# Cross attention and expert feed-forward: value products in key tiles four and one, shift rows and output transposes together behind key tile three

## The diff under test

The value products of key tiles 0 and 1 of a step stand in slot 3 of the same step, those of tiles 2 and 3 in slot 0 of the next one. The turning of the shift rows moves from behind slot 1 to place "a" of slot 2, and the output transposes stand right behind it. `normalize` comes in slot 3 ahead of the row maxima instead of behind them. The output projection `wout` moves from slot 1 to slot 0, place "b"; the statistics of its result are taken in slot 1 behind the row maxima. `pv_copy` moves from slot 1 to slot 0. `turn`, `xT` and `gate` keep their places.

```diff
-            if (u, place) == (1 if n else 2, "b") and n + 1 < STEPS:
+            if (u, place) == (2, "a") and n + 1 < STEPS:
                 ops.append(("shift", n + 1))
             if b + 1 < B:
                 ops += {(1, 3, "b"): [("turn", 2 * b + 2)], (3, 3, "a"): [("turn", 2 * b + 3)]}.get(at, [])
             if b:
-                ops += {(1, 0, "a"): [("oT", b - 1)], (1, 1, "a"): [("wout", b - 1)], (2, 0, "b"): [("xT", b - 1)],
+                ops += {(1, 0, "a"): [("oT", b - 1)], (1, 0, "b"): [("wout", b - 1)], (2, 0, "b"): [("xT", b - 1)],
                         (2, 3, "a"): [("gate", b - 1)]}.get(at, [])
...
-        VALUES_AT = {0: (0, 1), 1: (2, 3)}
-        TURN_AT = 3
+        TURN_AT = 2
...
# ScalarE
-                    if u == max(VALUES_AT) and n:
+                    if u == 0 and n:
                         pv_copy(n - 1)
...
# VectorE
                 if what == "wout":
                     residual(i)
-                    stats(1, i)
...
+                    if u == TURN_AT + 1 and n:
+                        normalize(n - 1)
                     if KT * n + u + LOOK < TILES:
                         row_max(*divmod(KT * n + u + LOOK, KT))
-                    if u == TURN_AT and n:
-                        normalize(n - 1)
+                    if (g, u) == (1, 1) and b:
+                        stats(1, b - 1)
...
# TensorE
-                    if u == TURN_AT and n:
-                        transpose_out(n - 1)
                     scores_free(n, u)
...
                         masked(n, u)
                     for op in misc_ops(n, u, "a"):
                         misc_op(*op)
-                    if u in VALUES_AT and n:
-                        values(n - 1, VALUES_AT[u])
+                    if u == TURN_AT and n:
+                        transpose_out(n - 1)
+                    if u == 0 and n:
+                        values(n - 1, (2, 3))
+                    if u == KT - 1:
+                        values(n, (0, 1))
                     for op in misc_ops(n, u, "b"):
                         misc_op(*op)
...
-            values(STEPS - 1, range(KT - 1))
-            values(STEPS - 1, [KT - 1])
+            values(STEPS - 1, (2, 3))
```

## The program it belongs to

```python
# x 4x256x128, ctx 4x512x128, 16 heads of 8, mask over keys; 8 experts of width 256, two per token, one shared
q = layernorm(x); k = v = ctx
energy = einsum("nqhd,nkhd->nhqk", q, k)
energy = where(mask == 0, -1e20, energy)
attn = softmax(energy / sqrt(8), axis=3)
x = x + einsum("nhqk,nkhd->nqhd", attn, v).reshape(N, Lq, 128) @ W_out.T + b_out
xt = layernorm(x)
scores = softmax(xt @ gate_w.T)                  # top 2 of 8 by scores + gate_bias
y = sum over e of mlp(xt, w1[e], w2[e], w3[e]) * combine[:, e]
x = x + y + mlp(xt, sw1, sw2, sw3)               # mlp = (silu(x w1') * (x w3')) w2'
```

## Where the time went without the edit

| | before |
|---|---|
| time, median of 3 runs | 217.73 us (217.61 to 217.99) |
| the profiled execution's own time | 217.62 us |
| its span | 215.8 us |
| TensorE (PE) busy | 200.4 us, 93% |
| VectorE (DVE) busy | 164.1 us, 76% |
| ScalarE (ACT) busy | 144.9 us, 67% |
| GpSimd (POOL) busy | 131.7 us, 61% |
| chain that ended last | PE 68%, DVE 21%, issue 4%, ACT 3%, DMA 2% |
| the 16 steps | about 25 to 133 us of the span |

### One profiled run, no edit

One profiled execution on the slowest core, in us unless ns is written; L12 is line 12 of the kernel. 1 busy time (PEld: TensorE's weight loads), 2 busy tenths in 40 slices (PEclk: granted clock), 3 DMA queues, 4 the chain that ended last, 5 costly groups with the idle time before them and its releaser, 6 DMA issues.

```text
span 215.8 us, 5605 instructions
## 1 busy us (share of the span) xinstructions
PE 200.4 (93%) x2166; PEld 126.3 (59%) x2166; DVE 164.1 (76%) x420; ACT 144.9 (67%) x181; POOL 131.7 (61%) x219
## 2 busy tenths in 40 slices
PE   1899899999999999999999999999989999999992
PEld 0564345454554544554544454788868888888871
DVE  4999988988798888987879901578986648667673
ACT  4772678888788797778886869469445445656541
POOL 6067996789797967936415800587804656567740
PEclk9999999999999999999999999999999999999998
DMA  6745993654008320040000003321004411422003
GB/s 195 224 99 95 284 332 127 173 98 173 3 28 235 93 90 3 0 125 6 0 3 3 0 6 103 121 49 49 2 6 147 166 53 28 142 83 66 0 0 97
DMA packets 14858, 18.91 MB, mean 88 GB/s; under 512 B 1456, under 2 KB 9456, under 8 KB 14832
## 3 DMA queue, kind: packets, MB, share of 16 engines
q1 hardware_dynamic: 14224, 18.17, 28.9%
q10 hardware_dynamic: 608, 0.39, 0.7%
HBM read 14.59 MB, written 0.56 MB: 70 GB/s over the span
## 4 chain that ended last, share of the span: by engine, by line
PE 68%; DVE 21%; issue 4%; ACT 3%; DMA 2%; POOL 0%; DVEq 0%; ACTq 0%
PE ps L1197 28%; PE ps L1182 15%; DVE junk L819 13%; PE ps L1116 8%; PE ps L1167 4%; PE ps L1153 4%; PE ps L1069 2%; DMA vN<-in_ctx 2%; PE ps L1061 2%; DVE g_p L983 1%; PE ps L1079 1%; DVE prob L978 1%; DVE k_st L983 1%; PE ps L1089 1%; PE ps L1073 1%
## 5 line engine op out<-in xcount | busy, mean ns | idle before, releaser
L819 DVE CUSTOM_DVE_ANT_0 junk<-ps,mask_b 128x512 bf16<-128x512 f32 x128 | 82.5, 687 | 12.2 <-PE ps L1116 11.8
L488 ACT ACTIVATE prob<-ps 128x1024 f32<-128x1024 f32 x64 | 65.5, 1026 | 21.8 <-PE ps L1167 21.7
L751 POOL TENSOR_TENSOR prob<-prob 128x512 f32<-128x512 f32 x32 | 44.6, 1412 | 38.2 <-ACT prob L506 28.5
L1116 PE MATMUL ps<-k_st,q_st 51*64 51x512 bf16 x256 | 42.9, 391 | 5.5 <-DVE rmax L819 0.8
L1197 PE MATMUL ps<-xn_p,w_p 128*128 128x512 f32 x168 | 42.8, 398 | 0.0
L1153 PE MATMUL ps<-q_st,k_st 51*64 51x256 bf16 x512 | 41.9, 278 | 0.0
L1197 PEld LDWEIGHTS ps<-xn_p,w_p 128*128 128x128 f32 x168 | 30.8, 188 | 6.9 <-issue 0.4
L1182 PE MATMUL ps<-prob,v_st 128*32 128x256 f32 x512 | 34.1, 385 | 0.2 <-ACT prob L488 0.2
L1116 PEld LDWEIGHTS ps<-k_st,q_st 51*64 51x64 bf16 x256 | 13.8, 104 | 25.7 <-issue 11.5
L506 ACT ACTIVATE prob<-ps 128x1024 f32<-128x1024 f32 x17 | 17.5, 1029 | 16.6 <-PE ps L1197 14.7
L1167 PE MATMUL ps<-mask_t,identb 64*64 64x512 bf16 x128 | 24.7, 377 | 0.0
(11 more groups left out here) (139 smaller groups left out, 334.5 us busy)
## 6 DMA issues: line engine op xcount, KB each, us to landing
prob<-comb_dram SPq DMA_DIRECT2D x16, 256.0 KB, 3.2
w_raw<-in_ffn SPq DMA_DIRECT2D x9, 384.0 KB, 3.5
k_st<-k_part SPq DMA_DIRECT2D x36, 64.0 KB
mask_i<-in_mask SPq DMA_DIRECT2D x4, 512.0 KB, 5.0
mask_ti<-in_maskT SPq DMA_DIRECT2D x4, 512.0 KB, 5.6
mask_s<-mask_t SPq DMA_DIRECT2D x8, 128.0 KB, 2.9
vN<-in_ctx SPq DMA_DIRECT2D x1, 768.0 KB, 8.7
kT<-in_ctxT SPq DMA_DIRECT2D x1, 512.0 KB, 8.8
```

Source lines behind the costliest of these rows:

```text
L488: nc.scalar.activation(prob[n % 2][:, u].rearrange("p j q -> p (j q)"), ps[:, bank:bank + 2, :].rearrange("p a q -> p (a q)"), ACT.Exp, sc ...
L751: G.tensor_tensor(own, own, cb[k % 3], ALU.mult).then_inc(scaled_ok, 1)
L819: V.tensor_tensor_reduce(out=junk[:, c, :], in0=ps[:, max_bank(n, w, c), :], in1=mask_b[:, QT * b + t, :], scale=1.0, scalar=LOWEST, op0=A ...
L1116: ins = T.matmul(ps[half:half + RG, max_bank(n, w, c), :], rows(q_st, b, c)[:, 2 * g + i, P * t + half:P * t + half + RG], rows(k_st, b, c ...
```

## Measured

The kernel now needs 2.8% more time.

The kernel after takes 224.02 us (223.86 to 224.16) against 217.84 beside it on the same chip: 1.0281 times as long, 95% interval 1.0266 to 1.0296. That is 6.2 us more. The forecast was 221.6, with 216.5 to 224.5 as the range, so the result lies 0.5 us inside its upper end.

A forecast was written before the change was run, and what follows sets the result against it. TensorE and VectorE were taken to bound the slots in turn. Minus 2.2, plus 4.4, 2 and 1.5 gave about 5.7 us more; with some taken off for unseen slack, the forecast was 221.6 us, range 216.5 to 224.5.

The forecast's parts named there:

- Two limits that take turns: In the 16 steps, TensorE bounds slots with value products (0.77 plus 1.00 us), VectorE those without (two row maxima, 1.3 us).
- Small products are no longer hidden: Six turns and two gate products in slot 3, 0.55 us each, now add to a full slot: plus 4.4 us.
- VectorE's statistics behind the projection: Residual statistics, at least 0.57 us a time, come between row maxima where VectorE sets the pace: some 2 us.
- Mask conversions and first statistics: At the end of slot 0 they find only 0.5 us of VectorE slack ahead of slots 1 and 2: 1 to 2 us.
- the turned pattern: VectorE bounds slots 1 and 2, TensorE 3 and 0; a step takes 6.62 us, gaining 2.2 us over 13 steps.
- slack not seen: An unspecified amount taken off the 5.7 us sum of losses, for slack the forecaster had not seen.
- The strongest rival named: VectorE catches up in slots 3 and 0, TensorE's 0.6 us idle per step mostly goes: near 213.5 us; faster 0.24.

## Review

### Why the prediction was right, and where it was off

**The main cause.** The kernel became 6.2 us slower (217.8 to 224.0), because the value products, 1.00 us of TensorE in each of two slots per step, moved into slot 3, next to small TensorE products that had been free there: turns of queries and gate products of about 0.55 us each, eight in all. With the value products alone put back in slots 0 and 1 the kernel took 218.79 us, so their place is worth 5.2 us. With the value products left in their new place, and three turns and two gate products moved away from them into slot 1, it took 220.59. The output projection's move from slot 1 to slot 0 is worth about 1.2: with it put back as well as the value products the kernel took 217.62. What that leaves of the change, the pairing of shift rows and transposes behind the third key tile and the division ahead of the row maxima, did not change the time (0.9991 of before, interval 0.9975 to 1.0007).

**Two limits that take turns: right.** The prediction held that a slot with value products is bound by TensorE (0.77 us of scores and 1.00 of values), a slot without by the two row maxima of VectorE, 1.3 us, because the ring of two banks lets TensorE run no further ahead. The trace after agrees: of TensorE's 10.9 us of idle time ahead of the row-maximum scores, 8.2 end with VectorE giving a bank back. No run changed the ring itself. The change only turned the pattern by one slot: slots 3 and 0 for TensorE, 1 and 2 for VectorE. A step with neither turn nor gate product in slot 3 had been worked out at 6.62 us, 0.17 less than the mean of before; in the trace it is 6.59, where the steps of before have 6.76 to 6.81. That the sum comes so near is luck in part: in the chain of the kernel after, the stretch from the head of slot 1 to the second half of slot 2 takes 1.85 us (111.23 to 113.08) where 1.75 had been put, and the output transposes (L1191) 0.23 where 0.37 had been put.

```profile
111.23 0.35 PE ps L1116 x2
...
114.04 0.23 PE ps L1191 x2
```

The gain is there all the same: with three turns and two gate products taken out of slot 3, the intervals of the three turns fell to 6.58 or 6.59 too. Those of the gate products fell to 6.98 or 6.99, as the turn moved into the slot 1 that follows added 0.39 there.

**Small products are no longer hidden: right, and the largest term, but mis-sized.** Six turns and two gate products in slot 3 had been hidden in time in which TensorE waited for VectorE (VectorE's shadow); now they add to a slot full of value products. They had been put at 0.55 us each, 4.4 us. Before, steps with and without one took 6.76 to 6.81 us. After, a turn behind the value products makes the interval 7.17 instead of 6.59: 0.58. But a turn or gate product ahead of them makes it 7.48 or 7.49: 0.90. The sum is 3 times 0.58 and 5 times 0.90, so 6.2 us. What the prediction missed is 0.3 us of waiting in each of the five: they share one bank with the shift rows, which now stand directly ahead of them in slot 2 and are read by ScalarE only behind an exponential of 1.02 us. With these products behind the value products instead of ahead of them the interval was 7.13 or 7.14, and the kernel took 222.94. With three turns and two gate products in slot 1, in VectorE's shadow, it took 220.59: 3.4 us of the loss taken back by moving 5 small products.

**VectorE's statistics behind the projection: too large.** They now come between row maxima in a slot that VectorE paces, and had been put at 2 us over three batches. Putting the value products back made the intervals with the projection 0.10 us shorter (8.27 to 8.17), but those without projection, turn or gate product 0.16 longer (6.59 to 6.75). So beside the projection the new place of the value products costs 0.26 a time, 0.8 in all. No run moved the statistics alone, so their share of the 0.8 is open. The projection's own move into slot 0 was a term that the prediction left out. It costs 0.4 a time (8.17 against 7.78, both with the value products in slots 0 and 1). The trace shows two waits for it. The projection waits for ScalarE's copy of the transposed output (2.0 us instead of 1.2 over four times in the kernel after). And VectorE's sum of the residual (L837) now stands ahead of the row maxima of slot 1 and waits for the projection (L1079) to end: VectorE stood idle for that 5.7 us over four times in the kernel after, against 1.8 us in one time with the projection back in slot 1. The chain of the kernel after in step 5:

```profile
56.67 0.70 PE ps L1079 x4
...
57.40 0.36 DVE xs L837
...
57.84 0.69 DVE junk L818
```

How the 0.4 divides between the two was not taken apart. With projection and statistics put back in the kernel after, 0.34 a time and 0.6 us in the total were gained.

**Mask conversions and first statistics: wrong.** These pieces of VectorE work at the end of slot 0 had been put at 1 to 2 us, since only 0.5 us of slack on VectorE was seen ahead of slots 1 and 2, which VectorE paces. A mask conversion stands on the chain of waits, and it still costs nothing. Two stretches of the chain of the kernel after, step 7 with a mask conversion and step 11 without, both from the head of slot 0 to the second half of slot 2 (L1116 are the row-maximum scores, L1182 the value products, L818 the reductions of the row maxima):

```profile
71.15 0.35 PE ps L1116 x2
...
72.84 0.49 DVE mask_b L793
...
73.41 0.69 DVE junk L818
...
74.78 0.30 PE ps L1116
...
109.45 0.23 PE ps L1116
...
110.23 1.00 PE ps L1182 x16
...
113.08 0.30 PE ps L1116
```

Both take 3.63 us. Without the conversion the value products of slot 0 fill the same time. The slack of 0.5 us had been read about rightly, but it is long enough for what it has to hold: between the row maxima of slot 0 and those of slot 1 lie 0.57 us (72.84 to 73.41), and the conversion takes 0.49 of them. The intervals say the same. Those with a gate product are 7.48 with a mask conversion behind it and without, and those with a turn ahead of the value products 7.49 with the first statistics behind it (steps 4 and 8) and without (step 12). For the turned masks, converted in steps 2, 6 and 10, the run with the small products behind the value products has a pair: 7.17 with a conversion (from step 1) and 7.14 without (from step 11). A piece on the chain is worth only what it exceeds the next path by.

**The sum.** Forecast: minus 2.2 for the turned pattern, plus 4.4 for the small products, 2 for the statistics and 1.5 for masks and first statistics, 5.7 in all, of which some 1.9 were taken off for slack not seen; so 3.8. Measured, by the twelve intervals: minus 2.4 (6.59 instead of about 6.79 in each), plus 6.2 for the eight products, 0.8 for the value products' place beside the projection and its statistics, and 1.2 for the projection's own move. That gives 5.8, where the intervals have grown by 5.86 (from 85.28 to 91.14); the last 0.3 us lie ahead of them and behind them. The terms that were too large (3.5 us for VectorE, where 0.8 was measured) and those too small or missing (1.8 for the small products, nearly all of it the wait for their bank, and 1.2 for the projection) nearly cancel. That 5.7 came so near 6.2 is luck; the direction and the largest term are not. Without the cancelling the sum would have been off by about 3 us. The amount taken off had no slack to stand on. The strongest rival named, that VectorE catches up in slots 3 and 0, TensorE loses its idle time and the kernel ends near 213.5 us, did not come: TensorE's idle time ahead of the row-maximum scores grew from 5.5 to 10.9 us.

### What to carry to other kernels

When slots of two limits take turns, do not ask only how long each slot is, but what each one hides: moving a long block into a slot makes all that had been free there cost its full length, here 0.58 us for a product of 0.55. Move the small work along with the shadow (five products moved: 3.4 us back), and look at who reads a shared bank last, because two users made neighbours wait for a copy that queues behind something longer. In an experiment, look at the trace before the total: in the run that moved all three gate products with the turns and still took 223.61 us, a gain of 3.4 us was there by step 13 and was lost again to a new wait in step 14.

### What the runs showed of the hardware

In the run with the second turn of queries and all three gate products of the 16 steps moved to slot 1, TensorE stood still for about 2.3 us in step 14 (until 128.2), and the matmuls behind it ran slower for a while. Windows of 2 us (columns: busy us and instructions of each engine, granted TensorE clock as a share, DMA share, GB/s):

```profile
124.00:126.00 2.00, 1.90 (x32) 1.02 (x32) 1.69 (x3) 1.89 (x3) 1.73 (x3) 1.00 0.00 0
126.00:128.00 2.00, 0.00 (x0) 0.00 (x0) 1.83 (x7) 1.26 (x2) 0.00 (x0) 1.00 0.00 0
128.00:130.00 2.00, 1.78 (x17) 0.91 (x18) 0.07 (x1) 0.00 (x0) 0.00 (x0) 0.69 0.03 8
130.00:132.00 2.00, 2.00 (x6) 1.42 (x5) 0.00 (x0) 0.00 (x0) 0.00 (x0) 0.50 0.00 0
132.00:134.00 2.00, 2.00 (x31) 0.75 (x29) 0.00 (x0) 0.94 (x1) 0.00 (x0) 0.95 0.00 0
```

The granted clock fell to 0.50, the lower of its two levels (1.2 instead of 2.4 GHz), behind an idle stretch, and came back after work. The Trainium skill, "TensorE: Matmul & The Clock Gate", Part 1, gives 1.2 GHz as the clock of an idle engine and 2.4 GHz as that of a busy one; this trace agrees on the two levels, with 0.50 in the window behind the idle stretch and 1.00 before it. The same matmuls on the chain of this run and then of the kernel after, where the windows of this part of the span all show 1.00:

```profile
128.22 1.44 PE ps L1182 x16
129.66 2.77 PE ps L1197 x6
...
130.20 1.07 PE ps L1182 x16
131.27 1.60 PE ps L1197 x6
```

The sixteen matmuls of value products took 1.44 us against 1.07, and six matmuls of the feed-forward part (L1197) 2.77 against 1.60. So one wait for VectorE cost twice: its own length, and about 1.5 us behind it at the lower clock. With the gate product of step 14 left in slot 3 the windows there show 1.00, and the kernel took 220.59 us instead of 223.61.
